# The small operations of a layer norm made for two tiles at a time in place of four

## The diff under test

The statistics are taken four tiles ahead in place of six. The small operations of the norm, made in steps 1, 5, 9, ... for four tiles, are made in steps 1, 3, 5, ... for two. Step 1 loses the statistics of tiles 6 and 7, which steps 2 and 3 now take. The number of loop turns stays at five.

```diff
-AHEAD = 6
+AHEAD = 4
...
         def grouped(k):
...
-            return (0, GROUP) if k > 0 and k % GROUP == 1 else None
+            return ((k + 3) % GROUP, (k + 3) % GROUP + 2) if k > 0 and k % 2 == 1 else None
 
         def groups_before(n, k):
 
-            return k + 2 if k <= 0 else (n - 1) // GROUP + 3
+            return k + 2 if k <= 0 else (n - 1) // 2 + 3
...
                 def normalise(j):
...
-                            wait(act, z_coef, n + 3 if k < 0 else (n + 2) // GROUP + 3)
+                            wait(act, z_coef, n + 3 if k < 0 else 3 if k < 2 else (n + 2) // 2 + 2)
...
                 if k == 1:
...
                     tile_stats(5)
                     subtract_log(1)
-                    tile_stats(6)
                     tile_mean_var(4)
                     tile_mean_var(5)
                     value_coefs()
                     attend()
-                    tile_stats(7)
-                    tile_mean_var(6)
                     block_max()
-                    tile_mean_var(7)
                     block_scale(0)
```

## The computation

```python
xn = (x - mean(x)) / sqrt(var(x) + 1e-5)            # over the 256 features
# attention part: a second norm of xn with gamma and beta, then
h      = layer_norm(xn) * gamma + beta
keys   = h @ Wk.T + bk
values = h @ Wv.T + bv
att    = keys @ Wka.T + bka
w      = exp(att / sqrt(256))
w      = w / cumsum(w, axis=tokens)
attn   = cumsum(w * keys, axis=tokens) * values
# feed-forward part: xn and the weight, each in blocks of 32 features, are scaled by
# the block's largest magnitude / 7.5 and rounded to a 6-bit grid, then
ffn    = xq_dequantised @ wq_dequantised.T + bias
out    = x + attn + ffn
```

## The kernel as it stood

| | before |
|---|---|
| time, median of 3 (lowest to highest) | 431.36 us (431.03 to 431.72) |
| profiled execution: time, span | 430.57 us, 428.8 us |
| TensorE matmul busy | 395.2 us, 92% of the span |
| VectorE busy | 387.9 us, 90% |
| GpSimd busy | 379.7 us, 89% |
| ScalarE busy | 324.8 us, 76% |
| mean granted TensorE clock | 0.978 |
| chain that ended last | PE 81%, DVE 13%, ACT 3%, DMA 1%, issue 1% |

### Profiler output for the unedited kernel

How to read it: one execution, slowest core, us unless ns; L and a number is a source line. 1 busy time by engine, 2 the same in 40 slices (tenths; PEclk the granted TensorE clock), 3 DMA queues, 4 the chain that set the end, 5 groups by cost and what they waited for, 6 DMA issues and landing times.

```text
span 428.8 us, 7798 instructions
## 1 busy us (share of the span) xinstructions
PE 395.2 (92%) x2293; PEld 233.8 (55%) x2293; DVE 387.9 (90%) x803; ACT 324.8 (76%) x511; POOL 379.7 (89%) x215
## 2 busy tenths in 40 slices
PE   4568259999999999999999999999999999999996
PEld 3433035566656655555556665556555666666564
DVE  3797999999999999999999999999999998888675
ACT  2455557888788888888888888888788888888650
POOL 2566858899999999999999999999999999999952
PEclk9999587999999999999999999999999999999999
DMA  6902256679898787777778887777765556767642
GB/s 184 325 18 51 69 127 110 178 177 179 195 196 193 145 184 174 173 177 176 179 169 192 196 196 181 149 174 180 178 168 131 125 136 148 148 147 149 147 99 99
DMA packets 165396, 67.76 MB, mean 158 GB/s; under 512 B 131200, under 2 KB 165376, under 8 KB 165376
## 3 DMA queue, kind: packets, MB, share of 16 engines
q1 hardware_dynamic: 165376, 67.52, 67.7%
HBM read 18.22 MB, written 16.78 MB: 82 GB/s over the span
## 4 chain that ended last, share of the span: by engine, by line
PE 81%; DVE 13%; ACT 3%; DMA 1%; issue 1%; POOL 0%; SPq 0%; DVEq 0%; POOLq 0%; ACTq 0%
PE product L448 15%; PE product L450 15%; PE product L449 15%; PE result_bank L489 7%; PE result_bank L467 6%; PE result_bank L466 6%; PE result_bank L468 6%; PE result_bank L460 3%; PE turned L448 3%; PE turned L450 3%; PE turned L449 3%; DVE bn L1003 3%; DVE sums L1064 2%; DMA xs<-in_L_attn_hidden_states 1%; DVE z L1127 1%
## 5 line engine op out<-in xcount | busy, mean ns | idle before, releaser
L448 PE MATMUL product<-z_turned,w_hi 128*128 128x512 f16 x320 | 123.1, 385 | 9.8 <-ACT keys L649 9.0
L449 PE MATMUL product<-z_turned,w_hi 128*128 128x512 f16 x320 | 123.1, 385 | 0.0
L450 PE MATMUL product<-z_turned,w_lo 128*128 128x512 f16 x320 | 122.9, 384 | 0.0
L1064 DVE TENSOR_TENSOR_SCAN sums<-w,zero_bank 128x512 f32<-128x512 f32 x64 | 77.3, 1209 | 0.8 <-ACT w L642 0.8
L1078 DVE TENSOR_TENSOR_SCAN pooled<-keys,zero_bank 128x512 f32<-128x512 f32 x64 | 76.8, 1201 | 0.1
L855 POOL TENSOR_TENSOR keys<-keys,w 128x1024 f32<-128x1024 f32 x32 | 75.7, 2366 | 0.0
L466 PE MATMUL result_bank<-w_hi,d_turned 128*128 128x256 f16 x256 | 70.1, 274 | 0.0
L467 PE MATMUL result_bank<-w_hi,d_turned 128*128 128x256 f16 x256 | 70.0, 273 | 0.0
L468 PE MATMUL result_bank<-w_lo,d_turned 128*128 128x256 f16 x256 | 69.9, 273 | 0.0
L842 POOL TENSOR_TENSOR d_parts<-xd,d_parts 128x1024 f16<-128x1024 f32 x32 | 68.3, 2136 | 1.1 <-ACT d_parts L598 1.1
L675 ACT ACTIVATE z<-xs,z_bias,rs 128x256 f32 (+1 forms) x120 | 67.4, 589 | 2.1 <-DVE z_bias L1051 2.1
(11 more groups left out here) (109 smaller groups left out, 652.9 us busy)
## 6 DMA issues: line engine op xcount, KB each, us to landing
xs<-in_L_attn_hidden_states SPq DMA_DIRECT2D x32, 512.0 KB, 4.6
result<-xs SPq DMA_DIRECT2D x31, 512.0 KB, 4.8
d_turned<-d_parts SPq DMA_TRANSPOSE x32, 4.7
result<-xs SPq DMA_DIRECT2D x2, 256.0 KB, 2.2
z_turned<-z_parts SPq DMA_TRANSPOSE x30, 4.4
wka_nat<-in_L_attn_Wka SPq DMA_DIRECT2D x1, 256.0 KB, 2.9
w_nat<-in_L_attn_Wk SPq DMA_DIRECT2D x1, 256.0 KB, 3.1
w_nat<-in_L_ffn_weight SPq DMA_DIRECT2D x1, 256.0 KB, 6.0
```

The source lines that it names most:

```text
L448: pe.matmul(bank[:], w_hi[m][:, f, rows], turned[:, 0, :, f], start=(f == 0), stop=False)
L449: pe.matmul(bank[:], w_hi[m][:, f, rows], turned[:, 1, :, f], start=False, stop=False)
L450: last = pe.matmul(bank[:], w_lo[m][:, f, rows], turned[:, 0, :, f], start=False, stop=(f == H - 1))
L1064: dve.tensor_tensor_scan(sums[:, k % 2, h], w[:, k % 2, h], zeros, 0.0, ALU.add, ALU.add).then_inc(sum_done, 1)
```

## Measured

New time over old: 1.0102, so slower.

| | before | after |
|---|---|---|
| time, median of 6 (lowest to highest) | 430.68 us (429.90 to 431.72) | 435.27 us (434.33 to 436.04) |
| ratio, 95% interval | | 1.0102 (1.0083 to 1.0120) |
| profiled execution: time, span | 430.57, 428.8 us | 434.54, 432.7 us |
| busy: TensorE / VectorE | 395.2 / 387.9 us | 394.7 / 393.0 us |

What follows compares the result with a forecast made beforehand. TensorE only just set the pace before, and VectorE was to become the limit. 431.4 + 5.3 for the middle - 2.1 for the start = 434.6 us, range 429.6 to 438.0.

Steps and rivals of the forecast that it cites:

- the lead of VectorE over TensorE: Middle, steps 2 to 27: VectorE's lead, under a microsecond, is soon gone, leaving about +5.3 us.
- A group costs 1.6 us: VectorE, middle: halving the small operations saves little, so each two-tile group costs 1.6 us, against about 1.7 before.
- VectorE needs 311.5 us for steps 2 to 27: Middle: 26 steps of 11.18 us plus 13 groups of 1.6 make 311.5 us, against 305.5; VectorE becomes the limit.
- TensorE sets the pace, and VectorE's idle 0.38 us is slack: Middle before the change: TensorE only just limits, matmuls filling 39.99 of 40 us; VectorE's 0.38 us wait counts as slack.
- The lighter first step brings 2.1 us: Step 1: some 3 us of statistics and aggregation leave VectorE; about 2.1 us of it should reach TensorE.
- The two tiles' statistics that moved to the last steps: End of the kernel: two tiles' worth of statistics falls in steps that had none; no cost in the sum.
- The other way out: Middle: groups mostly hide in VectorE's waits, costing 1.1 us or less; about 428.8 us; faster by over 0.2% given 0.21.

## Review

### Why the prediction was right

The main cause of the slowdown is that the changed kernel makes thirteen groups of nine small operations on VectorE in the middle where the kernel before made six. VectorE takes its operations in order and is the limit there: from 80 to 380 us of the changed kernel it waits for no other engine, and the 3.6 us of its idle time that the profile puts down to a load of x stay 3.6 us with six tiles of look-ahead. From TensorE's turn-back of the attention result in step 3 to the one in step 28 the time grew from 293.60 to 300.01 us. With the smaller groups alone, at the old look-ahead and with the old first step, the stretch took 299.81 us and the kernel 437.08. With 256 of 512 columns of the two VectorE operations that add the result to the input left out of the changed kernel, it fell to 292.85 us.

The prediction had the direction and this cause. One term of its sum, the lead of VectorE over TensorE, was wrong, and so was the reading behind it.

- *A group costs 1.6 us, nearly as much as for four tiles.* It measured 1.54 us (a step with a group took 12.71 us, one without 11.17), against 1.71 before. Nine operations lose little when they are halved, as the rows of one of them show, here the one that makes the norm's bias, in the kernel before for four tiles and in the changed one for two (rows by shape; busy us, mean ns, idle before):

```profile
L1051 DVE SCALAR_TENSOR_TENSOR z_bias<-zero_bank,rs 128x16 f32<-128x16 f32 x7 | 1.2, 174 | 0.2
```

```profile
L1051 DVE SCALAR_TENSOR_TENSOR z_bias<-zero_bank,rs 128x8 f32<-128x8 f32 x15 | 2.5, 166 | 0.6
```

  Sixteen elements take 174 ns and eight take 166. The Trainium skill, in "VectorE: DVE Perf Modes", section "The TRN2 errata — SBUF-src ops pay a fixed extra latency per instruction", says that many small tiles pay a fixed cost each, and gives (N+151)/0.96 ns for a float32 add, which it measured at N of 512 and 2048. An estimate by that page's formula is 174 ns for 16 elements and 166 for 8, and these two means agree.

- *VectorE needs 311.5 us for steps 2 to 27, where they now last 305.5.* From the first sum scan of step 2 to that of step 28 VectorE took 310.4 us after and 304.0 before. Both sums were a little high, and their difference, 6.0, a little low: it measured 6.4.

- *VectorE's lead over TensorE takes 0.7 us off, which leaves +5.3.* This term was mis-sized: the middle cost +6.4, so VectorE's further 6.4 us arrived in full. There was no lead to spend, because VectorE already held TensorE up before the change, by some 0.2 us for each group (a TensorE step of 11.87 against 11.69 us). All of VectorE's waits from 130 to 320 us of the kernel before are its own, "issue" being idle time in which it waited for nothing that the profile shows (us in total, times, longest):

```profile
DVE bn L1003 <- issue: 2.2, 8, 0.4
DVE rad L1021 <- DVE zero_bank L1012: 0.7, 4, 0.2
```

  With 256 of 512 columns of the two result-adding operations left out of the kernel before, the stretch from step 3 to step 28 fell from 293.60 to 292.37 us, which is 25 steps of TensorE's own 11.69 to 11.70.

- *TensorE sets the pace, and VectorE's idle 0.38 us is slack.* This is the reading behind the wrong term. The idle time of 0.38 us stands ahead of every fourth step, where a turn of the loop begins, and it is still there, as 0.61 us after a group, where VectorE is the limit. It is part of VectorE's step and not slack. And matmuls that fill 39.99 of 40 us did not prove TensorE the limit, as their records overlap: those of 512 columns are 0.38 us long and mostly start 0.22 us apart. Ahead of the turn-back that ends a long step of the kernel before, 0.39 us pass from one start to the next, and the 0.17 us lost there does not show in the sum:

```profile
265.74 0.38 PE L449 MATMUL product<-z_turned,w_hi 128*128 128x512 f16 x1
265.95 0.38 PE L450 MATMUL product<-z_turned,w_lo 128*128 128x512 f16 x1
266.34 1.06 PE L489 MATMUL result_bank<-ident,attn 128*128 128x128 f32 x8
```

  The Trainium skill, in "Perfetto Trace Analysis", section "Identifying the Most-Contended Engine", says that matmul busy share is not a good measure of how close a kernel is to roofline (the engine's peak). This trace agrees that the share misleads: it was full while time was lost. The spacing of one operation from step to step was the better measure.

- *The lighter first step brings 2.1 us.* From step 1's first sum scan on VectorE to step 3's turn-back on TensorE it brought 2.08 us (27.53 to 25.45), and with the shorter look-ahead alone 1.97 (27.53 to 25.56). That 2.1 of the 3 us taken off VectorE would arrive was an estimate, with no row behind it. The two tiles' statistics that moved to the last steps cost nothing: from step 28 to the end 56.97 us before, 56.95 after.

- *The other way out, groups that hide in waits at 1.1 us or less,* did not come: VectorE has no such waits in the middle. The time of that case, about 428.8 us, is near what the shorter look-ahead measured alone, 427.59, in a kernel that normalises half of the tiles with another tile's statistics.

The sum gave +3.2 us; the medians differ by 4.6 and the two profiled spans by 3.9. The 1.1 us missing from the middle is most of the 1.4 us between sum and medians. That the time itself came within 0.7 us of 434.6 is in part luck: the kernel before measured 430.68 us over six executions, where the sum started from 431.4.

### What to carry to other kernels

Operations on a few elements cost their number, not their size (here 166 ns for 8 elements and 174 for 16): gather them over as many tiles as the buffers allow, and count a finer grouping as added work on that engine. When two engines are within half a per cent of each other, measure each one's step from start to start of the same operation, and take an idle time for slack only if it goes away when the engine gets behind. The two halves of a change can point in opposite directions: here the lighter first step alone gave 0.8%, in a kernel with partly wrong statistics, and the finer groups alone took 1.3%.

### What the hardware showed that was not expected

VectorE stands idle for 0.38 to 0.41 us ahead of the first operation of a loop turn, in the kernel before at 137.1, 184.1, 231.1 and 278.1 us, 47 us (four steps) apart. Where a group comes just ahead of it, the idle time is 0.61 to 0.64 us; behind other groups it is 0.17. The same idle times are put down to a load of x in the changed kernel and to "issue" in the kernel with six tiles of look-ahead, so the name there is not a cause. What the 0.4 us is made of was not tried.
